# A two-layer decoder with expert blocks: the norm behind the expert tiles takes its root from ScalarE, and ranks over preceding groups are summed ahead of a group's own choices

## What was changed

Behind the last expert tile ScalarE first takes a root of a constant into a buffer that is no longer used, and then waits for VectorE's variances. VectorE adds eps, ScalarE takes the square root, VectorE takes the reciprocal and does one Newton step in place of the guess and three Newton steps. In the ranks, the terms of the tiles of preceding groups are summed before the wait for the group's own choices; behind this wait two matmuls are left. The number of matmuls in a group's ranks is the same (2, 4, 6 and 8).

```diff
@@ Routing.ranks
                 if g == 0:
                     pe.wait_ge(*self.tables_made.at(1))
+                else:
+                    pe.wait_ge(*self.marked.at(g))
+                for n in range(n0):
+                    mm(o[:, n0 * E:n1 * E].rearrange("p (n e) -> p n e", e=E), self.ones[:],
+                       self.either[:, n:n + 1, :].broadcast_to([P, n1 - n0, E]), n == 0, False)
                 pe.wait_ge(*self.marked.at(g + 1))
-                last = mm(o[:, n0 * E:n1 * E], self.earlier[:], self.either[:, n0:n1, :], True, False)
-                for n in range(n1 - 1):
-                    m = max(n0, n + 1)
-                    last = mm(o[:, m * E:n1 * E].rearrange("p (n e) -> p n e", e=E), self.ones[:],
-                              self.either[:, n:n + 1, :].broadcast_to([P, n1 - m, E]), False, True)
-                last.then_inc(*self.ranked.up())
+                mm(o[:, n0 * E:n1 * E], self.earlier[:], self.either[:, n0:n1, :], n0 == 0, False)
+                mm(o[:, (n1 - 1) * E:n1 * E], self.ones[:], self.either[:, n0, :], False, True).then_inc(*self.ranked.up())
@@ experts, scalar()
+                    act.activation(silu[0][:, 0:1], ident[:, 0:1], ACT.Sqrt)
+                    act.wait_ge(*spread_known.at(1))
                     if following:
+                        act.activation(tiny[0][:, 20:22], tiny[0][:, 16:18], ACT.Sqrt).then_inc(*rooted.up())
                         norm_scalar(turns_out + 1, 0, misc)
                     else:
+                        act.activation(normal[:, TILES:2 * TILES], normal[:, 0:TILES], ACT.Sqrt).then_inc(*rooted.up())
                         act.wait_ge(*last_scales.at(1))
@@ experts, vector()
+                    def norm_first(T):
+                        mean = T[:, 12:16].rearrange("p (t s) -> p t s", s=2)
+                        v, y, s = T[:, 16:18], T[:, 18:20], T[:, 20:22]
+                        row_stats(0, T)
+                        dve.wait_ge(link.sem, link.value)
+                        dve.tensor_scalar(v, mean[:, :, 1], EPS, None, ALU.add).then_inc(*spread_known.up())
+                        dve.wait_ge(*rooted.at(1))
+                        then(dve.reciprocal(y, s))
+                        newton(v, y, s)
+                        dve.wait_ge(link.sem, link.value)
+                        for i in range(2):
+                            normed_ = dve.tensor_scalar(X[:, i, :], X[:, i, :], T[:, 12 + 2 * i:13 + 2 * i], T[:, 18 + i:19 + i],
+                                                        ALU.subtract, ALU.mult)
+                        normed_.then_inc(x_normed, 1)
...
                         v, s = normal[:, 0:TILES], normal[:, TILES:2 * TILES]
-                        then(dve.tensor_scalar(v, mean_var[:, :, 1], EPS, None, ALU.add))
-                        first_guess(v, scales, s)
-                        for _ in range(3):
-                            newton(v, scales, s)
+                        dve.tensor_scalar(v, mean_var[:, :, 1], EPS, None, ALU.add).then_inc(*spread_known.up())
+                        dve.wait_ge(*rooted.at(1))
+                        then(dve.reciprocal(scales, s))
+                        newton(v, scales, s)
...
                         dve.wait_ge(*x_back[0].at(16))
-                        for part_ in range(4):
-                            norm_vector(0, tiny[0], part_)
+                        norm_first(tiny[0])
                         norm_lower(turns_out + 1, 0, misc)
```

More of the change, by code:

```diff
@@ L1835, in experts @@
                 last_scales, odd_normed, even_normed = S_("last_scales"), S_("odd_normed"), S_("even_normed")
+                spread_known, rooted = S_("q_projected"), S_("k_projected")
                 all_stats = normal[:, 0:6 * TILES].rearrange("p (n s) -> p n s", s=6)
```

## The computation

```
def _layernorm(x, axis=-1, eps=1e-05):
    m = jnp.mean(x, axis=axis, keepdims=True)
    v = jnp.var(x, axis=axis, keepdims=True)
    return (x - m) / jnp.sqrt(v + eps)
...
    _, idx = jax.lax.top_k(probs, TOPK)
    mask = jax.nn.one_hot(idx, E, dtype=probs.dtype).sum(-2)
    weights = probs * mask
    out = jnp.zeros_like(x)
    for e in range(E):
        h = jax.nn.silu(x @ w1[e]) * (x @ w3[e])
        out = out + h @ w2[e] * weights[:, e:e + 1]
...
    x = _layernorm(x + _L0_ffn_ref(x, ...), axis=-1)
...
    x = _layernorm(x + _L1_ffn_ref(x, ...), axis=-1)
    return x
```

## The kernel as it stood

| what | value |
|---|---|
| time, median of three | 1819.19 us |
| the profiled execution: its time, its span | 1821.97 us, 1820.7 us |
| PE (TensorE matmuls) busy | 1699.2 us, 93% of the span |
| DVE (VectorE) busy | 1440.2 us, 79% |
| ACT (ScalarE) busy | 1197.6 us, 66% |
| POOL (GpSimd) busy | 810.2 us, 44% |
| chain that ended last, by engine | PE 77%, DVE 11%, issue 4%, ACT 4%, DMA 3%, POOL 2% |

### Profiler output for the unedited kernel

How to read it: one execution, slowest core, us unless ns; L and a number is a source line. 1 busy time by engine, 2 the same in 40 slices (tenths; PEclk the granted TensorE clock), 3 DMA queues, 4 the chain that set the end, 5 groups by cost and what they waited for, 6 DMA issues and landing times.

```text
span 1820.7 us, 42785 instructions
## 1 busy us (share of the span) xinstructions
PE 1699.2 (93%) x15680; PEld 1496.6 (82%) x15680; DVE 1440.2 (79%) x3572; ACT 1197.6 (66%) x2998; POOL 810.2 (44%) x720
## 2 busy tenths in 40 slices
PE   7999988979999999699999999999999997897994
PEld 6989977758866777599999999999999996774883
DVE  5677756859956865599999999999999997686995
ACT  4766754326634543488888888888888885532663
POOL 4744422248844432444444444444444431224774
PEclk8999999989999999899999999999999999998997
DMA  5000019232338000000000000000000003402233
GB/s 175 24 1 1 1 58 362 89 98 45 53 71 265 11 3 2 23 12 13 13 13 13 30 13 13 13 12 12 13 13 1 1 2 120 171 2 86 45 53 70
DMA packets 51867, 91.74 MB, mean 50 GB/s; under 512 B 4592, under 2 KB 43632, under 8 KB 49232
## 3 DMA queue, kind: packets, MB, share of 16 engines
q1 hardware_dynamic: 42928, 78.16, 12.8%
q0 software_dynamic: 8160, 10.29, 3.6%
q10 hardware_dynamic: 576, 0.56, 0.1%
HBM read 56.13 MB, written 32.87 MB: 49 GB/s over the span
## 4 chain that ended last, share of the span: by engine, by line
PE 77%; DVE 11%; issue 4%; ACT 4%; DMA 3%; POOL 2%; SPq 0%; DVEq 0%; ACTq 0%; POOLq 0%
PE bank L100 63%; PE bank L2647 10%; DVE a_t L707 1%; PE bank L1923 1%; PE bank L1175 1%; DVE a_t L704 1%; DMA g_sums<-g_y,g_xs 1%; DMA c_sums<-c_y,c_xs 1%; PE bank L505 1%; POOL c_rows L1789 1%; PE bank L1895 1%; DVE XT_lo L222 0%; DVE e_PT_lo L2848 0%; DVE b_nm L1444 0%; DVE tiny L128 0%
## 5 line engine op out<-in xcount | busy, mean ns | idle before, releaser
L2747 ACT ACTIVATE e_P<-bank,e_st 128x496 f32<-128x496 f32 (+2 forms) x512 | 305.9, 599 | 32.4 <-DVE e_st L2829 32.4
L2825 DVE TENSOR_REDUCE e_st<-bank 128x1 f32<-128x496 f32 (+2 forms) x512 | 288.4, 571 | 35.8 <-PE bank L100 25.7
L2848 DVE TENSOR_TENSOR e_PT_lo<-bank,e_PT_hi 128x512 fp32r<-128x512 f32 (+1 forms) x448 | 281.0, 644 | 34.0 <-ACT e_PT_hi L2767 33.0
L2647 PE MATMUL bank<-ident,e_P 128*128 128x128 f32 (+1 forms) x1664 | 256.8, 273 | 4.0 <-DVE e_PT_lo L2848 3.9
L2767 ACT CAST e_PT_hi<-bank 128x512 fp32r<-128x512 f32 (+1 forms) x448 | 247.1, 554 | 18.2 <-PE bank L2647 10.6
L100 PE MATMUL bank<-e_PT_hi,e_kv 128*128 128x256 f32 (+1 forms) x832 | 232.6, 300 | 3.1 <-DVE e_cx_lo L2855 3.1
L100 PE MATMUL bank<-e_PT_lo,e_kv 128*128 128x256 f32 (+1 forms) x832 | 215.2, 279 | 0.0
L2647 PEld LDWEIGHTS bank<-ident,e_P 128*128 128x128 f32 (+1 forms) x1664 | 197.5, 140 | 17.6 <-issue 3.1
L100 PE MATMUL bank<-e_KT,e_qk_hi 128*128 128x496 f32 (+2 forms) x512 | 206.7, 404 | 5.6 <-ACT e_P L2747 4.3
L100 PE MATMUL bank<-e_KT,e_qk_lo 128*128 128x496 f32 (+2 forms) x512 | 176.9, 345 | 0.0
L100 PEld LDWEIGHTS bank<-e_PT_hi,e_kv 128*128 128x128 f32 (+1 forms) x832 | 157.2, 189 | 8.5 <-DVE e_cx_lo L2855 3.8
(11 more groups left out here) (489 smaller groups left out, 5359.3 us busy)
## 6 DMA issues: line engine op xcount, KB each, us to landing
c_wall<-in_c_w SPq DMA_DIRECT2D x8, 1536.0 KB, 18.9
g_wall<-in_g_w SPq DMA_DIRECT2D x8, 1536.0 KB, 19.9
c_rows<-normed SPq DMA_DIRECT2D x9, 1040.0 KB, 12.8
g_rows<-normed SPq DMA_DIRECT2D x9, 1040.0 KB, 13.1
e_stage<-in_e_w SPq DMA_DIRECT2D x16, 416.0 KB, 3.0
c_xs<-c_rows SPq DMA_DIRECT2D x23, 130.0 KB
g_xs<-g_rows SPq DMA_DIRECT2D x23, 130.0 KB
landing<-in_a_wo SPq DMA_DIRECT2D x2, 1024.0 KB, 6.1
```

The costliest lines, as they stand in the source:

```text
L2647: last = pe.transpose(o[0:rows, c * SEQ + i * P:c * SEQ + (i + 1) * P], p[:, i, k0:k0 + rows], ident[:])
L2747: act.activation(Pm[u % 2][:, i, STARTS[j]:STARTS[j] + n], bank[score_bank[j]][:, 0:n], ACT.Exp, bias=s[:, i, 4:5], accum_out=s[:, i, j:j ...
L2825: last = dve.tensor_reduce(s[:, i, j:j + 1], bank[score_bank[j]][:, 0:PIECES[j]], AX.X, ALU.max)
L2848: dve.tensor_tensor(lo, bank[tb_bank[at % 2]][0:rows, 0:n * SEQ].rearrange("p (c n) -> p c n", c=n), hi.bitcast(F32), ALU.subtract).then_i ...
```

## Forecast, written ahead of the run

Where the norms act, a chain of tiny dependent VectorE operations was taken to bound the kernel. From 1819.19 us, 2.25 for the norms and 0.2 for the ranks came off: 1816.7 us, 8 times in 10 between 1815.2 and 1818.4.

## Timing with the edit

New time over old: 0.9973, so close to no change.

The changed kernel took 1815.71 us, the median of eight runs (1813.66 to 1819.02); the kernel before beside it took 1819.78 us, also of eight (1818.15 to 1829.41). The ratio is 0.9973 with a 95% interval of 0.996 to 0.9985, so 4.9 us faster by the ratio (2.7 to 7.3) and 4.07 us by the medians. That is inside the forecast range, but 1.6 to 2 times the forecast gain of 2.5 us. The profiled execution of the changed kernel was the longest of its eight, 1819.02 us with a span of 1817.8 us, against 1821.97 us and 1820.7 us before.

What follows compares the result with a forecast made beforehand.

Steps and rivals of the forecast that it cites:

- two shorter chains of tiny operations: Norms behind block c's and g's tiles: about 1.14 us each, saving 1.07 and 1.18 us, 2.25 us together, on the path.
- The trip to ScalarE: In each norm, a small activation and both hand-overs hold VectorE for 0.34 us, as in the routing.
- strongest way to the other side: At the norms, root's table loads on the path or evicts block d's: over a microsecond each, ending near 1820 us.
- The ranks: Early sums in the routing: 0.1 to 0.3 us gained in block c, little of it in group 3, nothing in g.
- The sum is 1819.19 - 2.25 - 0.2 ... a gain of 0.13%: Whole kernel: time before less the norms' 2.25 us and the ranks' 0.2 us, about 1816.7 us.
- Faster by over 0.2%: Whole kernel: the outcome of a gain above 0.2%, given a chance of 0.17.

## Afterwards

### Why the prediction was right about the mechanism and short on the gain

**The main cause: two shorter chains of tiny operations, right.** The prediction put the two changed norms, behind the expert tiles of block c (the third sublayer) and of block g (the sixth), on the path that sets the end and gave 2.25 us for them, 1.07 in block c and 1.18 in block g. In the traces they are 1.09 and 1.14 us shorter, 2.23 us together, and a second profile of the same code has the same lengths within 0.01 us. That such a length reaches the end was shown by the opposite change: with 4.10 us added to block c's norm alone the kernel took 4.9 us more (95% interval 3.3 to 6.6), and with 4.20 us added to block g's alone 3.8 us more (2.0 to 5.6). With the norms alone changed and the ranks put back it was 1.8 us faster (from 3.8 faster to 0.2 slower), which fits the 2.2 us but by itself shows no gain.

**The trip to ScalarE, right.** The hand-over of the variances to ScalarE and of the root back was forecast from another one in the routing at 0.34 us; it held VectorE for 0.27 and 0.28 us. The prediction's strongest way to the other side was a load of the root's table on the path, or a reload of the table that block d needs. The load took 1.28 us and lay in ScalarE's idle time, 12 us ahead of its use, and block d's own load, which the kernel before has too, was followed by the same 9.47 us of waiting for TensorE in both kernels.

**The ranks, nearly nothing; the size given to them stays unproved.** For summing the preceding groups' terms of the ranks (the counts of earlier tokens per expert) ahead of a wait, the prediction gave 0.1 to 0.3 us in block c. In the first traces of the two kernels the logits behind group 2's ranks gained 0.12 us on the kernel before. Group 3 gained nothing, as the prediction expected of it: the early sums queue behind eight matmuls on constants that run until 386 us, after the group's own choices are known. With the ranks alone changed the kernel was 0.5 us slower (from 1.1 faster to 2.0 slower): no gain of 2 us hides there, and a tenth of a microsecond can't be seen in it.

**The step that failed: "The sum is 1819.19 - 2.25 - 0.2 ... a gain of 0.13%".** The sum took the rest of the kernel as fixed: what TensorE's clock does elsewhere in the kernel was put at nothing, without a reason. It isn't nothing: one fall of that clock in one place cost 1.6 us in the kernel before and 3.1 us in one profile of the changed kernel, and was missing in another. The first comparison gave 4.9 us (2.7 to 7.3), so the forecast 2.5 us lies just below its interval, though the measured 1815.71 us is inside the forecast range. The same code a second time gave 2.7 us (0.5 to 4.9). All 18 runs of the changed kernel average 1816.88 us; the 67 later runs of the kernel before (34, 21, and its 12 against itself) average 1820.00 us: 3.1 us, with a 95% half-width of about 1.4 us from the spreads of 2.8 and 1.9 us (2 x sqrt(2.8^2/18 + 1.9^2/67)). So 2.2 to 2.5 us fit the runs taken together, and the surplus over them, 0.6 to 0.9 us, does not stand clear of the spread. With the 12 runs of the norms alone added on one side and the 11 of the ranks alone on the other, 30 runs with the short norms against 78 without, the difference is 2.6 us with a half-width of 1.1, and hardly any surplus is left. That the first eight runs showed nearly twice the forecast was then, in the main, luck of the draw; this is the likeliest reading, and not shown.

What makes the spread can be seen in part. Single runs of one and the same code differ by 7 us and more, and their mean granted clocks (the share of 2.4 GHz that TensorE was given, as a mean over the run) differ with them. The table has the clocks at which both kernels have two runs or more:

| mean granted clock of the run | changed kernel, mean us (runs) | kernel before, mean us (runs) | difference |
|---|---|---|---|
| 0.975 | 1819.8 (2) | 1821.7 (6) | -1.9 |
| 0.977 | 1818.7 (2) | 1819.6 (23) | -0.9 |
| 0.978 | 1817.7 (5) | 1818.9 (13) | -1.2 |
| 0.979 | 1816.1 (4) | 1820.0 (5) | -3.9 |

Weighted by the changed kernel's 13 runs in it, the difference at the same clock is 2.1 us, near the 2.23 us of the norms. The rest of the 3.1 us goes with the changed kernel's higher mean clock, 0.9785 against 0.9769. Whether the shorter norm raises that clock, by moving later work against the falls, or the runs drew it, stays open: this division was made after the fact, with two to five runs of the changed kernel in a cell. The eight profiles point both ways. In the tail of block d the clock fell in all five profiles with the norms as before or lengthened, and in one of the three with the short norms. At the start of block f a fall that came earlier and cost 1.45 us less was met once with the short norms and once with the old ones (the ranks alone changed), and not in the second profile of the changed kernel.

**The chances.** Faster by over 0.2% had 0.17. The first comparison gave 0.27% and the second 0.15%, on the two sides of that bound. A spread of 2 to 3 us between runs of one kernel is nearly as large as the bound itself, 3.6 us, and the prediction had read no more than three runs of before within 1.5 us of each other.

### What to carry to other kernels

Where the whole chip waits for a handful of numbers per row, count dependent operations, not elements: each step here cost 0.20 to 0.21 us whatever it computed on 2 or 8 columns, and one trip to an idle engine with the function's table already loaded (0.27 us) replaced seven of them, with the reciprocal and one refining step left. Moving work ahead of a wait helps only if the engine is free there; look at what already stands in its queue. Before a gain of 0.1 to 0.3% is believed or explained, compare the old kernel with itself, and read the size from the rows of the changed stretch rather than from the total.

### What the hardware showed that was not expected

TensorE's clock can fall in one run and not in another at the same instruction of the same code. In the tail of block d the transposes are followed by 1.40 us of idle TensorE in all eight profiles, and behind it the clock fell in six of them. In the changed kernel's first profile the 24, 16 and 16 matmuls behind this idle time took 1.93, 0.86 and 0.83 us, all at 2.4 GHz; in a second profile of the same code 2.88, 1.51 and 1.51 us; in one of the two profiles of the unchanged kernel 1.93, 1.28 and 1.52 us. From the 24 matmuls to the next group of 16 behind the projections 4.88 us passed without the fall, 6.5 us with it in the unchanged kernel and 7.94 us in the second profile of the changed one. So one fall cost 1.6 to 3.1 us there, where both norms together save 2.2. At the start of block f the cost depended on what stood behind the fall: with the fall ahead of a wait of TensorE for VectorE, this wait shrank from 2.08 to 0.77 us and the stretch around it took 15.17 us; with the fall behind the wait the same stretch took 16.62 us. The Trainium skill, "TensorE: Matmul & The Clock Gate", section "Part 1: The HAM clock gate", says of a kernel's start that the number of matmuls met at the lower clock varies from run to run of one kernel. These profiles show the like in the middle of a kernel: one code had a granted clock of 1.00 and of 0.90 in the window from 720 to 740 us.
